# Expert pieces reordered; gathered rows transposed in the loop's first slot; v split by ACT and POOL in the loop's first two slots instead of by DVE

## Chip, cores and metric

One core of a Trainium2 chip runs the whole program in one launch. The metric is device time in microseconds (us) from launch to end. The engines are PE (TensorE, matrix products), DVE (VectorE), ACT (ScalarE), POOL (GpSimd) and SP (SyncE, which issues DMAs). Each works its own instructions in the order written and stops at semaphore waits.

## What is computed

Two transformer layers over x of shape 2 x 1024 x 128 (float32), 16 heads of width 8. Layer 0 keeps the 16 largest scores of each row, sets all other scores to zero (not to minus infinity), and applies softmax. Beside it stands a mixture of experts over the first 1024 tokens.

```python
xn = _layernorm(x)
# layer 0, attention
scores = einsum('bhqd,bhkd->bhqk', q, k) / sqrt(hd)
vals, idx = top_k(scores, 16)
sparse = zeros_like(scores).at[rows, idx].set(vals)
out = einsum('bhqk,bhkd->bhqd', softmax(sparse), v) @ Wo + bo
# layer 0, experts: 8 experts, 256 tokens each
gathered = xn[top_idx.T]
h = gelu(einsum('ecd,edf->ecf', gathered, W1) + b1)
out_e = einsum('ecf,efd->ecd', h, W2) + b2
y = zeros.at[tok].add(out_e * combine_weights[tok, e])
x = x + out + y
# layer 1: ordinary attention, and a linear layer with quantised x and weight
```

## The kernel before

Heads are worked in pairs, one batch at a time: a *slot* is 512 query rows of one head and batch, so a pair of heads makes a *turn* of 8 slots (0 to 7), and layer 0 has 8 turns. The first turn is written out, the other seven are a loop on every engine (`heads`), and three more slots drain the pipeline. A slot i passes through the engines over several slots: PE writes scores (`scores`, L1063, L1064) into two PSUM buffers S, and DVE finds the 16 largest of each row (`first8` L852, `replace` L864, `next8` L858), four groups of 128 rows in a slot. One slot later POOL works out threshold and maximum (`subtrahends`, L522 to L503), and PE brings them into the operands (`rows`). Then PE, ACT and POOL go through eight chunks of keys in three PSUM ring buffers: PE `shifted` (L1088), ACT `masks` (u, L675), PE `masked` (L1095, L1098), ACT `exps` (E, L682), POOL `unchosen` (L541). PE `weigh` sums E times v into the bank pv (L1111), ACT copies it (`copy_sums`, ot, L699), and PE folds it (`gather`, L1120). The keys that were not chosen are summed by PE `unchosen` (L1131) with Vm, which is v in three bfloat16 parts with a column of ones. POOL `numerators`, DVE `reciprocals` (L875) and POOL `divide` (L566) end the slot.

Each turn also works off one expert in six pieces on PE (`expert`, `MOE_SLOT`): m = 0 and 1 make the hidden layer (L1153), m = 2 and 3 the output (L1160, L1162), m = 4 and 5 put the output back to its tokens by a product with `hot`, a weighted one-hot matrix (L1166). They stand in slots 0, 1, 3, 4, 5 and 6. PE goes on past the end of such a slot's work only when ACT has emptied ring 2 (`s_moc`). ACT moves the result (L721: bias added, into `pre`), and the gelu in between goes to and fro: POOL `curve` (L457, L459, L461: square, polynomial, times x), ACT `bend` (tanh, L734), POOL `gelu` (L466, L468). `bend` stands at the end of ACT's slots 1 and 2, ahead of the next slot's `copy_sums`. POOL also makes `hot` (`places`, L479) in slots 3 and 4 and adds the result up (`add_up`, L486) in slots 6 and 7; most of these stand behind `divide` and ahead of the last two `unchosen` of the slot.

Ahead of the loop DVE splits v (`split_values`, L904 to L915), POOL issues the gathers of tokens and of their weights (L435), PE transposes the 2048 gathered rows (L1051) into the score banks, ACT copies them (gT, L670), and PE waits for all of that before it makes the first scores.

Of the kernel before, what the change touches and what calls it, by code (L numbers as in the profile page):

```python
# [72 lines left out]
def build(nc, a, out):  # L73
    with ExitStack() as ctx:
# [9 lines left out]
        def dram(name, shape, dt):  # L84
# [56 lines left out]
              .rearrange("p (k n) -> p k n", k=KC) for t in (x1, xn)]  # L141
        R = sb("R", [P, 2, SEQ])
# [30 lines left out]
        pre, poly, bent = qf, qr[:, 0, :], qr[:, 1, :]  # L173
        summed = qr
# [12 lines left out]

        am = sb("am", [P, TILES * NB])
# [34 lines left out]
        s_Vm = sem("s_Vm")  # L223
# [38 lines left out]
        MOE_SLOT = {0: 0, 1: 1, 3: 2, 4: 3, 5: 4, 6: 5}  # L262
# [135 lines left out]
        def _(pool):  # L398
# [51 lines left out]
            pool.drain()  # L450

            def curve(g, f2):

                wait(pool, s_moc, g * MOE_STEPS + f2 + 1)
                if f2 == 1:
                    wait(pool, s_bent, g * 2 + 1)
                pool.tensor_tensor(poly, pre[:, f2, :], pre[:, f2, :], ALU.mult)  # L457
                pool.drain()  # L458
                pool.tensor_scalar(poly, poly, CUBIC, 1.0, ALU.mult, ALU.add)  # L459
                pool.drain()  # L460
                pool.tensor_tensor(poly, poly, pre[:, f2, :], ALU.mult).then_inc(s_poly, 1)  # L461

            def gelu(g, f2):

                wait(pool, s_bent, g * 2 + f2 + 1)
                pool.tensor_scalar(bent, bent, 1.0, 0.5, ALU.add, ALU.mult)  # L466
                pool.drain()
                pool.tensor_tensor(hT[:, 2 * f2:2 * f2 + 2, :].rearrange("p f c -> p (f c)"), bent, pre[:, f2, :],  # L468
                                   ALU.mult).then_inc(s_hT, 1)

            def places(g, c):
# [7 lines left out]
                pool.tensor_scalar(hot[:, c, :], iota[:, :], at_w[:, 0:1], at_w[:, 1:2], ALU.is_equal, ALU.mult) \  # L479
                    .then_inc(s_hot, 1)  # L480

            def add_up(g, h):

                wait(pool, s_moc, g * MOE_STEPS + h + 5)
                half = ffn_out[:, h * CH:(h + 1) * CH]
                pool.tensor_tensor(half, half, summed[:, h, :], ALU.add).then_inc(s_added, 1)  # L486

            def attention(l):
# [80 lines left out]
                def slot(g, s, first, last):  # L569
# [14 lines left out]
                    if l == 0:  # L584
# [4 lines left out]
                        if s == 3 and not last:  # L589
                            gelu(g, 1)  # L590
                        lagged(2, unchosen, 4)
                        lagged(2, unchosen, 5)
                        lagged(3, divide, g, s, 3)
                        values()
# [27 lines left out]
        def _(act):  # L622
# [44 lines left out]

            for c in range(NCH):
                act.wait_ge(s_gT, c + 1)
                act.copy(gT[:, c * CH:(c + 1) * CH], bank[c]).then_inc(s_gTc, 1)  # L670
            def attention(l):
# [37 lines left out]
                def expert(g, m):  # L709
# [3 lines left out]
                    if m < 2:  # L713
                        if not isinstance(g, int) or g >= 1:

                            wait(act, s_hT, g * 2 + m - 1)
# [12 lines left out]
                def bend(g, f2):  # L729

                    wait(act, s_poly, g * 2 + f2 + 1)
                    if f2 == 1:
                        wait(act, s_hT, g * 2 + 1)
                    act.activation(bent, poly, ACT.Tanh, scale=BEND).then_inc(s_bent, 1)  # L734

                def slot(g, s, first, last):
# [10 lines left out]
                    if l == 0:  # L747
# [5 lines left out]
                        lagged(3, copy_result)  # L753
                        lagged(2, exps, 4)
# [14 lines left out]
                        if s in (1, 2) and not last:  # L769
                            bend(g, s - 1)  # L770
# [43 lines left out]
        def _(dve):  # L814
# [84 lines left out]
            def split_values():  # L899

                left = R[:, :, :].rearrange("p a (t h d) -> p (a t) h d", h=HEADS, d=HD)
                v4 = v_sb[:, :, :].rearrange("p t (h d) -> p t h d", h=HEADS)
                for b in range(BATCH):
                    dve.memset(Vm[b], 0.0)  # L904
                dve.drain()
                for i in range(PARTS):
                    for b in range(BATCH):
                        t = slice(b * KC, (b + 1) * KC)
                        part = Vm[b].rearrange("p k (h i w) -> p k h i w", h=HEADS, i=PARTS)[:, :, :, i, :]
                        if i == 0:  # L910
                            dve.memset(part[:, :, :, HD], 1.0)
                        dve.tensor_copy(part[:, :, :, 0:HD], (v4 if i == 0 else left)[:, t, :, :])
                        if i < PARTS - 1:
                            dve.drain()
                            dve.tensor_tensor(left[:, t, :, :], (v4 if i == 0 else left)[:, t, :, :],  # L915
                                              part[:, :, :, 0:HD], ALU.subtract)
                    dve.drain()
                dve.nop().then_inc(s_Vm, 1)
# [69 lines left out]
            dve.wait_ge(s_vc[0], NCH)  # L988
            split_values()
# [16 lines left out]
        def _(pe):  # L1006
# [40 lines left out]
            pe.wait_ge(s_xg, 16 * CCH)  # L1047
            for c in range(NCH):
# [277 lines left out]
```

## Time and profile before

| | us |
|---|---|
| median of 3 runs | 1643.19 (1640.76 to 1646.29) |
| profiled execution, its own time | 1649.51 |
| its span, first to last instruction | 1647.3 |
| busy in it: PE, DVE, ACT, POOL | 1420.7, 1300.3, 1070.0, 830.0 |
| first L852 of layer 0 (the loop begins on DVE) | 58.12 |
| last step of layer 0's thresholds on POOL (L532) | 1088.34 |

The span is cut by the first DVE instruction of each slot, L852 of group 0; between two such starts lies one slot as DVE sees it. The trace names PE's weight loads PEld; PEclk is TensorE's granted clock as a share of 2.4 GHz, so 0.5 means 1.2 GHz.

### The profile page before, as it was taken

Reading aid. Unit: us, or ns where it says so; the run is one execution under the profiler, and the core shown is the slowest. Engines: PE = TensorE matmul, PEld = TensorE weight load, DVE = VectorE, ACT = ScalarE, POOL = GpSimd, SP = SyncE. Lnnn points to the kernel's source line nnn. Section 1 sums busy time; section 2 is a strip of 40 time slices with the busy share of each in tenths; the row PEclk is TensorE's granted clock in tenths of the full one; section 3 lists DMA queues with packets and bytes.
Section 4 is the critical chain, followed back from the end, with each engine's and each line's share of the span. In section 5 each row is a group of like instructions: output and inputs, shape, how many; then the busy total and the mean of one; then the engine's idle time right before and its main releaser. Section 6 shows DMA issues by size and latency. Waiting matters only on the chain.

```text
span 1647.3 us, 34009 instructions
## 1 busy us (share of the span) xinstructions
PE 1420.7 (86%) x9254; PEld 602.2 (37%) x9254; DVE 1300.3 (79%) x1614; ACT 1070.0 (65%) x2150; POOL 830.0 (50%) x2195
## 2 busy tenths in 40 slices
PE   4489889889879889888888988986789999999998
PEld 2234333334334333334343333333233333333333
DVE  7899989889888888897988987836687777777772
ACT  4166766666666666676666766664357777777775
POOL 6576676576577567567657657650121111111110
PEclk9599989899889889998989988998689999999999
DMA  4200000000000000000000000001200000000000
GB/s 119 80 14 9 22 15 9 10 28 8 10 16 21 10 15 17 15 15 15 17 16 15 9 23 1 1 1 39 75 15 23 22 21 21 21 21 21 21 7 26
DMA packets 26759, 35.70 MB, mean 22 GB/s; under 512 B 4161, under 2 KB 12513, under 8 KB 26594
## 3 DMA queue, kind: packets, MB, share of 16 engines
q1 hardware_dynamic: 25570, 32.61, 6.1%
q0 software_dynamic: 1024, 1.12, 0.3%
q8 instruction: 75, 1.23, 0.3%
q14 instruction: 90, 0.74, 0.2%
HBM read 25.86 MB, written 7.86 MB: 20 GB/s over the span
## 4 chain that ended last, share of the span: by engine, by line
PE 56%; issue 18%; ACT 7%; DVE 7%; POOL 6%; POOLq 5%; DVEq 0%; DMA 0%; ACTq 0%
PE ring L1088 12%; PE pv L1111 11%; PE pv L1120 6%; PE S L1063 6%; PE S L1064 5%; DVE R L864 3%; PE ring L1095 3%; PE ring L1098 3%; ACT E L682 3%; PE pv L1131 2%; PE ring L1166 2%; POOLq L458 1%; ACT u L675 1%; POOL u L541 1%; ACT ot L699 1%
## 5 line engine op out<-in xcount | busy, mean ns | idle before, releaser
L682 ACT ACTIVATE E<-ring 128x512 f32<-128x512 f32 x1024 | 578.9, 610 | 254.4 <-PE ring L1098 221.9
L1088 PE MATMUL ring<-Qop,Kop 99*128 99x512 bf16 x1024 | 388.9, 401 | 57.9 <-ACT Qop L688 28.1
L852 DVE MAX8 top<-S 128x8 f32<-128x1024 f32 x256 | 313.8, 1226 | 131.5 <-PE S L1064 131.3
L854 DVE TENSOR_REDUCE rowmax<-S 128x1 f32<-128x1024 f32 x256 | 310.9, 1217 | 132.3 <-PE S L1064 132.1
L541 POOL TENSOR_SCALAR u<-u 128x512 bf16<-128x512 bf16 x512 | 303.8, 615 | 94.6 <-PE ring L1098 94.1
L675 ACT ACTIVATE u<-ring 128x512 bf16<-128x512 f32 x512 | 307.1, 601 | 45.6 <-PE ring L1088 45.6
L864 DVE MATCH_REPLACE8 R<-top,S 128x1024 f32<-128x1024 f32 x256 | 311.0, 1215 | 0.0
L858 DVE MAX8 top<-R 128x8 f32<-128x1024 f32 x256 | 309.5, 1209 | 0.0
L1111 PE MATMUL pv<-E,Vst 128*32 128x512 f32 x2048 | 279.4, 618 | 0.8 <-ACT E L682 0.7
L1063 PE MATMUL S<-Kop,Qop 72*128 72x512 bf16 x512 | 205.7, 402 | 35.4 <-DVE R L864 22.6
L1088 PEld LDWEIGHTS ring<-Qop,Kop 99*128 99x128 bf16 x1024 | 102.8, 105 | 358.1 <-ACT E L682 198.6
L1095 PE MATMUL ring<-Qop,second 102*128 102x512 bf16 x512 | 211.2, 412 | 0.2
L1098 PE MATMUL ring<-u,neg_ident 128*128 128x512 bf16 x512 | 211.0, 412 | 0.0
L1064 PE MATMUL S<-Kop,Qop 72*128 72x512 bf16 x512 | 205.1, 401 | 0.0
L1120 PE MATMUL pv<-fold,ot 128*128 128x9 f32 x1024 | 138.1, 262 | 59.5 <-ACT ot L699 59.5
L1120 PEld LDWEIGHTS pv<-fold,ot 128*128 128x128 f32 x1024 | 135.2, 204 | 104.9 <-ACT ot L699 102.3
L513 POOL TENSOR_SCALAR sub<-rowmax 128x4 f32<-128x4 f32 x64 | 20.0, 313 | 294.1 <-DVE rowmax L854 294.1
L699 ACT COPY ot<-pv 128x512 f32<-128x512 f32 x128 | 75.7, 591 | 64.0 <-PE pv L1111 64.0
L688 ACT CAST Qop<-ring 6x512 bf16<-6x512 f32 (+1 forms) x128 | 74.0, 578 | 55.1 <-PE ring L1076 53.8
L1063 PEld LDWEIGHTS S<-Kop,Qop 72*128 72x128 bf16 x512 | 50.1, 98 | 133.0 <-issue 61.5
L1095 PEld LDWEIGHTS ring<-Qop,second 102*128 102x128 bf16 x512 | 58.9, 115 | 57.5 <-issue 13.1
L566 POOL TENSOR_TENSOR o_nat<-num,rden 128x32 f32 (+1 forms) x64 | 15.4, 240 | 123.8 <-DVE rden L875 123.8
(183 smaller groups left out, 1353.5 us busy)
## 6 DMA issues: line engine op xcount, KB each, us to landing
Qop<-q_d SPq DMA_DIRECT2D x64, 144.0 KB
Kop<-k_d SPq DMA_DIRECT2D x192, 48.0 KB
yT<-in_L_ffn_W_dram SPq DMA_DIRECT2D x16, 256.0 KB, 3.7
q_d<-parts_q SPq DMA_DIRECT2D x12, 256.0 KB, 3.2
k_d<-parts_k SPq DMA_DIRECT2D x4, 768.0 KB, 5.4
out_dram<-x_sb SPq DMA_DIRECT2D x4, 256.0 KB, 2.7
xn_d<-xn SPq DMA_DIRECT2D x1, 512.0 KB, 3.3
wg<-ffn_combine_weights_dram,idx POOLq DMA_INDIRECT x16, 3.4
```

The source lines that it names most:

```text
L541: pool.tensor_scalar(u[:, par, kc, :], u[:, par, kc, :], 1.0, 0.0, ALU.min, ALU.max).then_inc(s_ones[l], 1)
L675: act.activation(u[:, par, kc, :], ring[kc % 3][:, :], ACT.Relu, scale=-STEEP).then_inc(s_mask[l], 1)
L682: act.activation(E[:, par, kc, :], ring[kc % 3][:, :], ACT.Exp).then_inc(s_E[l], 1)
L852: dve.max(top[:, par, t, 0:8], S[t % 2][:, :]).then_inc(s_m1[l], 1)
L854: dve.tensor_reduce(rowmax[:, par, t:t + 1], S[t % 2][:, :], AX_X, ALU.max).then_inc(s_m2[l], 1)
L858: dve.max(top[:, par, t, 8:16], R[:, t % 2, :]).then_inc(s_m2[l], 1)
L864: dve.match_replace(R[:, t % 2, :], top[:, par, t, 0:8], S[t % 2][:, :], LOW).then_inc(s_mr[l], 1)
L1063: pe.matmul(S[t % 2][:, 0:CH], q, Kop[k][b][0:QROWS, 0:CH], start=True, stop=True)
L1088: pe.matmul(ring[kc % 3][:, :], Kop[k][b][0:KROWS, kc * P:(kc + 1) * P], Qop[k][b][0:KROWS, half * CH:(half + 1) * CH], start=True, stop=True,
L1095: pe.matmul(ring[kc % 3][:, :], second[0:XROWS, :], Qop[k][b][0:XROWS, half * CH:(half + 1) * CH], start=False, stop=False, skip_group_che ...
L1111: m = pe.matmul(pv[32 * j:32 * j + 32, :], Vst[b][:, kc, :], E[:, par, kc, :], start=(kc < 4), stop=(kc >= 4), skip_group_check=True)
L1120: m = pe.matmul(pv[:, t * VW:(t + 1) * VW], ot[:, t * P:(t + 1) * P], fold[:, :], start=True, stop=True)
```

## The change

- `MOE_SLOT`: the pieces m = 2 to 5 go from slots 3, 4, 5, 6 to slots 4, 5, 6, 7.
- ACT makes the square as well (`ACT.Square`, two more activations in m = 0 and in m = 1), POOL's `curve` has two steps instead of three. Each half of the hidden layer has its own buffer for the square, so the two halves need not wait for each other. `summed` moves to the buffer of `pre`.
- ACT `bend` moves from the end of slots 1 and 2 to the middle of slots 2 and 3, behind `copy_result`.
- On POOL the expert steps stand ahead of `divide`. `places` makes half of `hot` at a time, in slots 3 to 6. `add_up` goes to slot 7 and to slot 0 of the next turn.
- The gathered rows are transposed inside slot 0 of the first turn, behind the second group of scores, into ring and pv.
- v is split by ACT (six casts, L684 of the changed kernel) and POOL (four subtractions, L459 of the changed kernel, 128 x 1024 each); DVE only writes the columns of ones and zeros.
- PE no longer waits for Vm and gT ahead of the loop; it waits for Vm at the first use, and for gT at the first expert piece.

```diff
-        MOE_SLOT = {0: 0, 1: 1, 3: 2, 4: 3, 5: 4, 6: 5}
+        MOE_SLOT = {0: 0, 1: 1, 4: 2, 5: 3, 6: 4, 7: 5}
...
+            for i in range(PARTS - 1):
+                for b in range(BATCH):
+                    pool.wait_ge(s_Vpart, 2 * i + b + 1)
+                    pool.tensor_tensor(v_left[b], v_of[b] if i == 0 else v_left[b], Vpart[b][:, :, :, i, 0:HD],
+                                       ALU.subtract).then_inc(s_Vleft, 1)
...
             def curve(g, f2):
                 wait(pool, s_moc, g * MOE_STEPS + f2 + 1)
-                if f2 == 1:
-                    wait(pool, s_bent, g * 2 + 1)
-                pool.tensor_tensor(poly, pre[:, f2, :], pre[:, f2, :], ALU.mult)
+                pool.tensor_scalar(square[:, f2, :], square[:, f2, :], CUBIC, 1.0, ALU.mult, ALU.add)
                 pool.drain()
-                pool.tensor_scalar(poly, poly, CUBIC, 1.0, ALU.mult, ALU.add)
+                pool.tensor_tensor(square[:, f2, :], square[:, f2, :], pre[:, f2, :], ALU.mult).then_inc(s_poly, 1)
...
+                half = slice(h * CH, (h + 1) * CH)
+                pool.tensor_scalar(hot[:, c, half], iota[:, half], at_w[:, 0:1], at_w[:, 1:2], ALU.is_equal, ALU.mult) \
...
+                        if s == 0 and not first:
+                            add_up(g - 1, 1)
                         if s == 1 and not last:
                             curve(g, 0)
                         if s == 2 and not last:
                             gelu(g, 0)
                             curve(g, 1)
+                        if s == 3 and not last:
+                            gelu(g, 1)
                         if s in (3, 4) and not last:
-                            places(g, s - 3)
-                        if s in (6, 7) and not last:
-                            add_up(g, s - 6)
+                            places(g, s - 3, 0)
+                        if s in (5, 6) and not last:
+                            places(g, s - 5, 1)
+                        if s == 7 and not last:
+                            add_up(g, 0)
+                        lagged(3, divide, g, s, 3)
+                        values()
...
+            act.wait_ge(s_vc[0], NCH)
+            act.wait_ge(s_xnd, 16)
+            for b in range(BATCH):
+                value_part(0, b)
+            act.wait_ge(s_gT, 1)
             for c in range(NCH):
-                act.wait_ge(s_gT, c + 1)
-                act.copy(gT[:, c * CH:(c + 1) * CH], bank[c]).then_inc(s_gTc, 1)
+                act.copy(gT[:, c * CH:(c + 1) * CH], (ring + [pv])[c][:, :]).then_inc(s_gTc, 1)
+            for i in range(1, PARTS):
+                for b in range(BATCH):
+                    value_part(i, b)
...
-                            n = act.activation(pre[:, m, f * CAP:(f + 1) * CAP], src[:, f * CAP:(f + 1) * CAP],
-                                               ACT.Identity, bias=b1_sb[:, col])
+                            part = slice(f * CAP, (f + 1) * CAP)
+                            act.activation(pre[:, m, part], src[:, part], ACT.Identity, bias=b1_sb[:, col])
+                            n = act.activation(square[:, m, part], src[:, part], ACT.Square, bias=b1_sb[:, col])
...
                         lagged(3, copy_result)
+                        if s in (2, 3) and not last:
+                            bend(g, s - 2)
...
                         lagged(1, masks, 3)
-                        if s in (1, 2) and not last:
-                            bend(g, s - 1)
...
                         phase1(1)
+                        if first and s == 0:
+                            gathered()
...
-                    pe.wait_ge(s_Vm, 1)
-                    pe.wait_ge(s_gTc, NCH)
-                    pe.wait_ge(s_ph[0], 2 * NCH)
+                    pe.wait_ge(s_vc[0], NCH)
```

PE from the end of the projections to the first scores, first before, then changed (ident with E is the transpose of the gathered rows, Kop with Qop are scores, xnT with yT is the expert piece m = 0).

```order
L1040 MATMUL S<-Wv,xnT 128x128 x16
L1051 MATMUL S<-ident,E 128x128 [waits vc0,s_xg]
L1051 MATMUL S<-ident,E 128x128 x3
```

```order
L1051 MATMUL S<-Wv,xnT 128x128 x16
L1068 MATMUL S<-Kop,Qop 128x512 [waits ld000,s_pad,vc0]
L1069 MATMUL S<-Kop,Qop 128x512
L1068 MATMUL S<-Kop,Qop 128x512
L1069 MATMUL S<-Kop,Qop 128x512
L1151 MATMUL ring<-ident,E 128x128 [waits s_xg,ph0]
L1151 MATMUL ring<-ident,E 128x128 x11
L1151 MATMUL pv<-ident,E 128x128 x4
L1068 MATMUL S<-Kop,Qop 128x512 [waits replaced0]
L1069 MATMUL S<-Kop,Qop 128x512
L1174 MATMUL ring<-xnT,yT 128x256 [waits s_W1,s_gTc]
L1174 MATMUL ring<-xnT,yT 128x256
```

The transposes have moved behind the first four score products.

ACT from the copies of v to the first threshold row, before and changed (x, xn and hot hold the parts and the rest of v; L721 and L748, L749 belong to the expert).

```order
L662 COPY v_sb<-S 128x512 [waits v0] x4
L670 COPY xnT<-S 128x512 [waits s_gT] x4
L721 ACTIVATE qf<-ring,b_sb 128x256 [waits s_mo,p20]
L721 ACTIVATE qf<-ring,b_sb 128x256
L688 CAST Qop<-ring 6x512 [waits thr0]
```

```order
L684 CAST x<-v_sb 128x128x8 [waits s_xnd,vc0]
L684 CAST xn<-v_sb 128x128x8
L692 COPY xnT<-ring 128x512 [waits s_gT]
L692 COPY xnT<-ring 128x512 x2
L692 COPY xnT<-pv 128x512
L684 CAST x<-hot 128x128x8 [waits s_Vleft]
L684 CAST xn<-hot 128x128x8 [waits s_Vleft]
L684 CAST x<-hot 128x128x8 [waits s_Vleft]
L684 CAST xn<-hot 128x128x8 [waits s_Vleft]
L748 ACTIVATE qf<-ring,b_sb 128x256 [waits s_mo,p20]
L749 ACTIVATE qr<-ring,b_sb 128x256
```

Four casts, each waiting for a subtraction of POOL, now stand ahead of the first expert piece.

ACT in the loop, from the end of slot 1 to the middle of slot 2, before and changed (qr is the polynomial, ot the copy of pv).

```order
L682 ACTIVATE E<-ring 128x512 [waits A0]
L251 REGISTER_ALU
L675 ACTIVATE u<-ring 128x512 [waits D0]
L251 REGISTER_ALU
L734 ACTIVATE qr<-qr 128x512 [waits s_poly]
L699 COPY ot<-pv 128x512 [waits pv0]
```

```order
L725 COPY ot<-pv 128x512 [waits pv0]
L708 ACTIVATE E<-ring 128x512 [waits A0]
L256 REGISTER_ALU
L701 ACTIVATE u<-ring 128x512 [waits D0]
L708 ACTIVATE E<-ring 128x512 [waits A0]
L256 REGISTER_ALU
L701 ACTIVATE u<-ring 128x512 [waits D0]
L733 COPY res<-pv 128x144 [waits num0,res0]
L256 REGISTER_ALU
L759 ACTIVATE qr<-qr 128x512 [waits s_poly]
```

The tanh now stands behind the copy of pv and of the result instead of ahead of them.

## Rows read from the trace of the kernel before

**Rows 1.** Waits: who waited for whom, us in total, times, longest.

```profile
DVE top L852 <- PE S L1064: 131.3, 100, 5.0
...
PE pv L1120 <- ACT ot L699: 59.5, 60, 4.2
...
ACT qr L734 <- POOL qr L461: 25.4, 15, 3.2
```

**Rows 2.** Stretches, cut at DVE's slot starts: length; PE, PEld, DVE, ACT, POOL; PEclk; DMA.

```profile
160.82:174.71 13.89, 12.16 (x94) 5.11 (x94) 13.89 (x18) 10.63 (x22) 8.67 (x25) 1.00 0.06 22
174.71:954.08 779.37, 672.53 (x4631) 288.71 (x4632) 675.09 (x818) 513.34 (x1020) 517.19 (x1286) 0.92 0.05 15
...
463.67:478.56 14.89, 12.00 (x92) 5.02 (x92) 13.98 (x18) 10.70 (x21) 10.92 (x28) 1.00 0.02 5
478.56:499.19 20.63, 16.05 (x102) 7.50 (x102) 14.20 (x19) 11.38 (x23) 16.07 (x33) 0.83 0.09 28
499.19:515.32 16.13, 14.84 (x102) 6.47 (x102) 14.09 (x18) 10.43 (x22) 12.26 (x28) 0.89 0.00 0
515.32:530.67 15.35, 13.99 (x96) 5.86 (x96) 14.10 (x18) 10.71 (x22) 10.95 (x31) 1.00 0.06 21
530.67:545.71 15.04, 13.70 (x96) 5.69 (x96) 14.01 (x19) 10.65 (x22) 9.43 (x26) 1.00 0.01 2
545.71:561.57 15.86, 12.23 (x91) 5.04 (x92) 13.97 (x19) 10.29 (x21) 9.46 (x26) 0.96 0.08 24
```

**Rows 3.** Timeline at the end of slot 2: start, us, engine; in brackets idle before, releaser.

```profile
479.66 1.26 POOL L461 TENSOR_TENSOR qr<-qr,qf 128x512 f32<-128x512 f32 x1
...
480.96 0.63 ACT L734 ACTIVATE qr<-qr 128x512 f32<-128x512 f32 x1 [3.17 <-POOL qr L461]
...
482.12 1.87 PE L1120 MATMUL pv<-fold,ot 128*128 128x9 f32 x8 [4.20 <-ACT ot L699]
```

**Rows 4.** Timeline where the loop turns, from slot 7 to slot 0.

```profile
560.23 0.58 PE L1063 MATMUL S<-Kop,Qop 72*128 72x512 bf16 x1 [2.42 <-DVE R L864]
...
561.57 1.23 DVE L852 MAX8 top<-S 128x8 f32<-128x1024 f32 x1 [1.89 <-PE S L1064]
```

**Rows 5.** Timeline of the loop's start in layer 0, and in layer 1.

```profile
44.46 2.94 SPq L345 DMA_DIRECT2D Kop<-k_d  x3
...
52.67 3.68 PE L1051 MATMUL S<-ident,E 128*128 128x128 f32 x16 [14.76 <-DMA E<-xn_d,idx]
...
58.12 1.23 DVE L852 MAX8 top<-S 128x8 f32<-128x1024 f32 x1 [3.28 <-PE S L1064]
...
65.76 1.02 POOL L448 COPY wcol<-wg 128x2 f32<-128x2 f32 x8 [2.63 <-DMA wg<-ffn_combine_weights_dram,idx]
...
66.72 0.94 POOL L449 MEMSET wout<- 128x1024 f32 x1
...
70.96 1.22 DVE L852 MAX8 top<-S 128x8 f32<-128x1024 f32 x1
...
1155.87 2.80 SPq L345 DMA_DIRECT2D Kop<-k_d  x3
...
1165.35 7.07 DVE L854 TENSOR_REDUCE rowmax<-S 128x1 f32<-128x1024 f32 x6 [9.33 <-PE S L1064]
```

**Rows 6.** Groups by shape, count, busy, mean ns: loop, start, gathers early, gathers late.

```profile
L479 POOL TENSOR_SCALAR hot<-iota,at_w 128x1024 f32<-128x1024 f32 x14 | 53.2, 3801 | 2.5 <-issue 2.5
...
L461 POOL TENSOR_TENSOR qr<-qr,qf 128x512 f32<-128x512 f32 x14 | 17.7, 1265 | 2.1
...
L721 ACT ACTIVATE qf<-ring,b_sb 128x256 f32<-128x256 f32 x28 | 11.8, 471 | 6.3 <-PE ring L1153 6.3
...
L662 ACT COPY v_sb<-S 128x512 f32<-128x512 f32 x4 | 2.0, 610 | 0.0
...
L435 POOL DMA_INDIRECT wg<-ffn_combine_weights_dram,idx x3 | 5.1, 1710 | 0.9 <-issue 0.9
L435 POOL DMA_INDIRECT E<-xn_d,idx x2 | 2.8, 1400 | 0.6 <-issue 0.6
...
L435 POOL DMA_INDIRECT wg<-ffn_combine_weights_dram,idx x6 | 5.7, 944 | 1.8 <-issue 1.8
```

More of the change, by code:

```diff
@@ L141, in build @@
               .rearrange("p (k n) -> p k n", k=KC) for t in (x1, xn)]
+        Vpart = [Vm[b].rearrange("p k (h i w) -> p k h i w", h=HEADS, i=PARTS) for b in range(BATCH)]
+        v_of = [v_sb[:, b * KC:(b + 1) * KC, :].rearrange("p t (h d) -> p t h d", h=HEADS) for b in range(BATCH)]
         R = sb("R", [P, 2, SEQ])
@@ L172, in build @@
         W2b = yT[:, 1, :].rearrange("p (c d) -> p c d", c=FFC)
-        pre, poly, bent = qf, qr[:, 0, :], qr[:, 1, :]
-        summed = qr
+        pre, square = qf, qr
+        summed = qf
         hT = wout[:, SRC:SRC + FFC * CAP].rearrange("p (f c) -> p f c", f=FFC)
@@ L185, in build @@
         hot = sb("hot", [P, 2, SRC])
+        v_left = [hot[:, b, :].rearrange("p (t h d) -> p t h d", h=HEADS, d=HD) for b in range(BATCH)]
         am = sb("am", [P, TILES * NB])
@@ L714, in expert @@
                         if not isinstance(g, int) or g >= 1:
-                            wait(act, s_hT, g * 2 + m - 1)
+                            wait(act, s_added, g * 2 + m - 1)
                         for f in range(2):
@@ L731, in bend @@
                     wait(act, s_poly, g * 2 + f2 + 1)
-                    if f2 == 1:
-                        wait(act, s_hT, g * 2 + 1)
-                    act.activation(bent, poly, ACT.Tanh, scale=BEND).then_inc(s_bent, 1)
+                    act.activation(square[:, f2, :], square[:, f2, :], ACT.Tanh, scale=BEND).then_inc(s_bent, 1)
                 def slot(g, s, first, last):
@@ L897, in attention, with value_sums @@
                 heads(dve, slot)
-            def split_values():
-                left = R[:, :, :].rearrange("p a (t h d) -> p (a t) h d", h=HEADS, d=HD)
-                v4 = v_sb[:, :, :].rearrange("p t (h d) -> p t h d", h=HEADS)
+            def value_sums():
                 for b in range(BATCH):
[L904 to L918, printed above, removed]
+                    part = Vm[b].rearrange("p k (h i w) -> p k h i w", h=HEADS, i=PARTS)
+                    dve.memset(part[:, :, :, 0, HD], 1.0)
+                    m = dve.memset(part[:, :, :, 1:PARTS, HD], 0.0)
+                m.then_inc(s_Vone, 1)
             def finish(l):
@@ L1044, in _ @@
             project(0)
-            pe.wait_ge(s_xg, 16 * CCH)
-            for c in range(NCH):
-                pe.wait_ge(s_vc[0], c + 1)
-                for k in range(QT):
-                    m = pe.transpose(bank[c][:, k * P:(k + 1) * P], xg[:, QT * c + k, :], ident[:, :])
-                m.then_inc(s_gT, 1)
             def attention(l):
@@ L1125, in unchosen @@
                 def unchosen(g, s, i, par, b, lag):
+                    if isinstance(i, int) and i in (0, 2):
+                        pe.wait_ge(s_Vpart, PARTS * 2 - 1 + i // 2)
+                        pe.wait_ge(s_Vone, 1)
                     wait(pe, s_ones[l], KC * (i + 1))
@@ L1135, in unchosen, with gathered @@
                     m.then_inc(s_res[l], 1)
+                def gathered():
+                    pe.wait_ge(s_ph[0], 2 * NCH)
+                    pe.wait_ge(s_xg, 16 * CCH)
+                    for c in range(NCH):
+                        for k in range(QT):
+                            n = pe.transpose((ring + [pv])[c][:, k * P:(k + 1) * P], xg[:, QT * c + k, :], ident[:, :])
+                    n.then_inc(s_gT, 1)
                 def expert(g, m, i):
@@ L1148, in expert @@
                         wait(pe, s_moc, g * MOE_STEPS + 4)
-                        wait(pe, s_hot, g * 2 + 2)
+                        wait(pe, s_hot, g * 4 + 2)
+                    if m == 5:
+                        wait(pe, s_hot, g * 4 + 4)
                     if m < 2:
```

29 lines of the change are left out of this document (15 added, 14 removed).

## The prediction, made before the run

> **What bounds the kernel now.** Start with the waits [rows 1]. DVE, whose three passes over the scores are the longest chain in layer 0, waits 131.3 us for scores; PE waits 59.5 us for ACT's copy ot; ACT waits 25.4 us for POOL's polynomial, up to 3.2 us at a time. These are links of one chain. Then cut the span at DVE's slot starts [rows 2]. The shortest slot shown, slot 7 of the written-out first turn, takes 13.89 us with DVE busy throughout: that is DVE's floor, and that slot has neither an expert piece nor a loop turn. Slot 6 of the loop, with a piece, takes 15.04. Six turns of the loop take 779.37 us, 129.9 each, against eight floors of 111.1. So a turn has 18.8 us over DVE's floor, and the question is in which slots. In the turn shown, slot 3 alone takes 20.63 us and slot 4 16.13, and in both TensorE's clock is granted less than fully (0.83 and 0.89). The timeline ahead of slot 3's stall gives the cause [rows 3]: POOL ends the polynomial at 480.92, ACT has stood still for 3.17 us at the tanh, the copy ot stands behind the tanh on ACT, PE stands still for 4.20 us at L1120, and the scores that DVE needs stand behind that on PE. After the stall the eight products of L1120 take 1.87 us and the clock of the slot is at its lower level, 1.2 GHz, for part of the time. The last view is the loop's turn [rows 4]: PE stands still for 2.42 us although the replace it is put down to is older, and DVE for 1.89 us. Slot 7 carries that, 15.86 us without an expert piece.
>
> **The loop, part by part, for one turn.** Each slot is set against the clean ones of rows 2, 13.89 us without a piece, 15.04 us with one.
>
> Slots 2 and 3: the tanh goes behind the two copies of a later slot, by when POOL's polynomial, begun a slot earlier, is long done. The 3.17 us of ACT's wait and PE's 4.20 us go [rows 3], and slot 3 loses its expert piece too. What is late next is DVE itself. I put slot 2 at 14.2 and slot 3 at 14.7 (before 14.89 and 20.63), a little over the floor, since POOL's pieces of these slots now stand ahead of the last `unchosen`: -0.7 and -5.9.
>
> Slots 4 to 6: they hold pieces before and after. Before, one `hot` of 3.80 us [rows 6] stood in slot 3 and another in slot 4; halves of 1.9 us now spread over four slots. In slot 3 POOL still has gelu, half of `hot` and `divide` ahead of `unchosen`, so its thresholds for slot 4 may come late by some 0.5 us. Slot 4 15.5, slot 5 15.05, slot 6 unchanged: -0.6, -0.3 and 0.
>
> Slot 7: it had no piece, and that slack covered part of the gap where the loop turns. With m = 5 in it the slot is a 15.04 and pays the gap of 2.42 [rows 2, 4] on top: 17.5 against 15.86, +1.6. This is the cost of the new `MOE_SLOT`.
>
> Slots 0 and 1: two more activations of 256 columns, 0.47 us each or 0.9 us a slot at most [rows 6], stand ahead of E and of the release of ring 2. They take the room of short waits; I take 0.2 a slot, between 0 and 0.9: +0.4. POOL's square goes, at no gain, since POOL is not late there. The additions and the shorter polynomial are hidden by the wait for `divide`, whose operand comes late from DVE.
>
> Sum: -0.7 - 5.9 - 0.6 - 0.3 + 1.6 + 0.4 = -5.5 us a turn, over seven turns of the loop -38.5. For the written-out turn I take 0, because its stall is short: of the 15 waits in rows 1 it has one.
>
> **The start of the loop.** Before, DVE's first slot begins at 58.12, held by the transposes behind the gathers, which begin at 52.67 [rows 5]. Now it is held by the load of Q and K. In layer 1 DVE begins 9.48 us after the issue of Kop (1165.35 - 1155.87); the same from 44.46 gives 53.9 [rows 5], 4.2 us earlier. The transposes, 3.68 us, and their copies then fit between score groups: PE would otherwise wait for DVE to free S. But slot 1 does not start earlier. At the end of slot 0 PE waits for ACT to empty m = 0, and ACT now has four casts ahead of it, each behind a subtraction on POOL. The chain: POOL's gathers, five of which took 1.71 and 1.40 us beside DVE's split, take 0.94 us as the later ones do [rows 6], which saves 3 x 0.77 + 2 x 0.46 = 3.2 us, so the memset that ended at 67.66 [rows 5] ends at 64.5. Four subtractions of 1024 columns at twice 1.265 us [rows 6] make 10.1: 74.6. The last cast, 1024 columns at 2.0 us for four copies of 512 [rows 6], takes 1.0: 75.7. Four activations of m = 0 take 1.7: 77.4. Scores and DVE's start take another 1.1: slot 1 starts at 78.5 instead of 70.96 [rows 5], 7.5 us later, and DVE idles for some 11 us in between. Later slots don't win this back, since DVE is their floor. No row shows a subtraction of this shape with a bfloat16 operand. Below, the 128 x 512 row as it is, 1.27 us each, makes it +2.5; above, the row of `hot`, 3.80 us each, with gathers no faster than before, makes it +15.8. I take 10.1 for four, since L461 is the same operation.
>
> A rule speaks against this move. The Trainium skill, "GPSIMD Engine Reference", section 3.1, gives a two-input elementwise operation on 2048 float32 as 4497 ns on GpSimd against 2293 ns on VectorE, and section 4.1 would leave such work on VectorE. L461 shows a similar rate. By an estimate from that page four subtractions take 9.0 us and the time would be 1 us lower.
>
> **Sum.** -38.5 + 7.5 = -31 us. The profiled execution took 1649.51 us (span 1647.3), 0.4% over the median of the three runs, 1643.19; in its own terms the changed kernel takes 1618.5, and on the median's 1612.
>
> **Rivals.**
> *The clock recovers.* If PE is no longer stopped in slot 2, the lower level may vanish from slots 2 to 5 altogether: then 13.89, 13.89, 15.04 and 15.04, -1.0 - 6.7 - 1.1 - 0.3, with +1.6 -7.5 a turn, -53 in seven, and 1598 with the start; with the cheap start 1593. For it: 0.83 stands in the very slot with the stall [rows 2]. Against it: the loop's turn stays.
> *The clock stays low.* Only ACT's own wait goes, 25.4 us [rows 1], since half-speed stretches come whatever the cause; slot 7 costs 11 (7 x 1.6) and the start 7.5: -7, 1636. For it: slot 4 had 0.89 with PE busy for 14.84 of 16.13 us [rows 2], with no stall like slot 3's. The Trainium skill, "TensorE: Matmul & The Clock Gate", section "A second HAM failure mode: psum-queue depth-cycling", says that short idles between groups of products alone make the clock swing; by that rule the low stretches stay, as slot 4's 0.89 would have it.
> *A dear start.* The subtractions take 3.8 us each and the gathers don't speed up: -38.5 + 15.8, 1620.
> *Slower.* POOL's pieces now stand ahead of `divide` and of the last four `unchosen`, which the next slot's thresholds follow on POOL; PE's `rows`, and behind it the last scores of the slot, wait for those. If the thresholds come late in the five slots 3 to 7 by L us beyond what I have taken, a turn costs 5 L. At L = 0.9 the gain of 31 us is gone; at 1.5, 7 x 7.5 = 52 us make it 1664. For it: POOL is busy for 16.07 of 20.63 us in slot 3 [rows 2], and there it is filled. Against it: in slots 6 and 7 it has over 5 us to spare.
>
> **How the numbers follow.** The forecast has 0.52, the clock that recovers 0.15, the clock that stays low 0.14, the dear start 0.10, the slower one 0.09. 1612 us is the forecast's time. About 0.3% (5 us) is what a measurement of this kernel can tell from no change, so faster means under 1638. The forecast, the dear start, the recovering clock and half of the low clock (1636 lies at that edge) are faster: 0.84. The rest of the low clock and a slower case of small L are the same: 0.08. Slower 0.08. The range goes from 1592 (recovering clock, cheap start) to 1638 (low clock), which leaves out the slower case and a part of each of the two clock cases.
>
> **What would show it.** In the waits, L759 (the tanh) no longer waits for POOL's polynomial. Slot 3 near 14.7 us and slot 7 near 17.5. First slot on DVE at 53.9, the second at 78.5, and DVE waiting about 11 us between them for PE, PE for ACT's L749, ACT's cast for POOL. POOL's subtractions near 2.5 us. A PE that waits for POOL's thresholds in slots 3 to 7 would make the prediction wrong, and so would a clock below 0.9 in slot 3 without a stall ahead of it.

## The result and the profile after

The changed kernel takes 1590.93 us (median of four runs, 1584.22 to 1593.75), the kernel before 1644.17 beside it: a ratio of 0.9672 (95% interval 0.9637 to 0.9708), 53 us less. The forecast was 31 us less, and the time lies 1 us below its range. The profiled execution is the fastest of the four (1584.22, span 1582.4), so the two traces differ by 65 us where the medians differ by 53; sizes below that come from traces are that much on the large side. Three executions among those of the experiments and of the kernel before took 1799 to 2360 us at a granted clock of 0.54 to 0.73; all times and ratios below are of the other ones.

The waits of the changed kernel, as in [rows 1]. The tanh (now L759) no longer appears among them, and DVE's wait for scores has fallen from 131.3 to 81.9 us, of which 24 stand in the start (10.37 + 13.69, below).

```profile
DVE top L877 <- PE S L1069: 81.9, 66, 13.7
...
POOL o_nat L574 <- DVE rden L900: 69.3, 75, 6.7
...
PE pv L1125 <- ACT ot L725: 24.8, 60, 0.7
```

The row in the middle has a counterpart that the prediction didn't look at. Before, POOL waited for DVE's reciprocals at `divide` for more than twice as long (both rows include layer 1, with 53.5 us each; in layer 0 the wait went from 123.5 to 15.8 us):

```profile
POOL o_nat L566 <- DVE rden L875: 176.9, 121, 5.3
```

Stretches of the changed kernel, cut as in [rows 2]: the six turns, and slots 0 and 2 to 7 of one of them.

```profile
182.78:901.84 719.06, 638.66 (x4632) 275.36 (x4633) 672.33 (x818) 519.38 (x1045) 510.81 (x1308) 0.98 0.05 16
423.17:438.29 15.12, 14.14 (x98) 6.14 (x96) 14.14 (x18) 11.40 (x24) 9.57 (x26) 0.89 0.00 1
...
452.53:466.42 13.89, 12.27 (x95) 5.29 (x95) 13.89 (x18) 11.16 (x23) 10.22 (x26) 1.00 0.02 5
466.42:480.72 14.30, 13.16 (x92) 4.92 (x91) 13.98 (x19) 10.27 (x22) 11.96 (x30) 0.88 0.09 24
480.72:495.39 14.67, 13.52 (x102) 6.19 (x102) 14.00 (x19) 10.20 (x22) 12.47 (x32) 1.00 0.05 17
495.39:510.11 14.72, 13.39 (x102) 6.20 (x102) 13.99 (x18) 10.32 (x22) 10.64 (x29) 1.00 0.07 22
510.11:525.14 15.03, 13.70 (x96) 5.71 (x96) 14.00 (x18) 10.64 (x22) 10.50 (x28) 1.00 0.00 1
525.14:542.45 17.31, 13.55 (x96) 5.69 (x97) 14.09 (x18) 10.87 (x22) 9.58 (x26) 1.00 0.07 22
```

A turn has gone from 129.9 to 119.8 us (719.06 / 6), and the clock in it from 0.92 to 0.98. Of the 24 slots 2 to 5 of these six turns, 13 had a clock of 0.91 or less before, and 3 have one after (slot 3 of the turn shown, slot 4 of the last two turns). By slot, mean of the six turns:

| slot | 0 | 1 | 2 | 3 | 4 | 5 | 6 | 7 |
|---|---|---|---|---|---|---|---|---|
| before | 16.87 | 14.87 | 15.59 | 20.35 | 15.56 | 15.63 | 15.04 | 15.97 |
| after | 15.40 | 14.23 | 13.89 | 13.96 | 15.07 | 14.72 | 15.03 | 17.54 |
| forecast of the difference | +0.2 | +0.2 | -0.7 | -5.9 | -0.6 | -0.3 | 0 | +1.6 |
| difference | -1.5 | -0.6 | -1.7 | -6.4 | -0.5 | -0.9 | 0 | +1.6 |

Timeline of the changed kernel at the end of slot 2, the place of [rows 3]:

```profile
464.14 1.27 POOL L467 TENSOR_TENSOR qr<-qr,qf 128x512 f32<-128x512 f32 x1
...
465.37 0.24 POOL L574 TENSOR_TENSOR o_nat<-num,rden 128x32 f32 x1
465.49 0.61 ACT L725 COPY ot<-pv 128x512 f32<-128x512 f32 x1
465.58 3.49 POOL L549 TENSOR_SCALAR u<-u 128x512 bf16<-128x512 bf16 x6
...
466.15 1.06 PE L1125 MATMUL pv<-fold,ot 128*128 128x9 f32 x8 [0.40 <-ACT ot L725]
...
467.71 0.96 PE L1139 MATMUL pv<-x,u 128*128 x32
...
468.88 0.63 ACT L759 ACTIVATE qr<-qr 128x512 f32<-128x512 f32 x1
```

The polynomial (L467) ends ahead of ACT's copy instead of after it, `divide` (L574) finds its reciprocal ready, and POOL's u (L549) begin 13.05 us after the slot's start on DVE (452.53). Before, the same place on POOL reads:

```profile
475.48 0.24 POOL L566 TENSOR_TENSOR o_nat<-num,rden 128x32 f32 x1 [2.18 <-DVE rden L875]
475.70 0.62 POOL L466 TENSOR_SCALAR qr<-qr 128x512 f32<-128x512 f32 x1
...
480.90 2.92 POOL L541 TENSOR_SCALAR u<-u 128x512 bf16<-128x512 bf16 x5
```

There u began 17.23 us after the slot's start (463.67): behind 2.18 us of waiting, the steps, and the square that ACT makes now.

The start of the changed kernel, against [rows 5]:

```profile
54.93 1.23 DVE L877 MAX8 top<-S 128x8 f32<-128x1024 f32 x1 [10.37 <-PE S L1069]
...
64.36 1.02 POOL L453 COPY wcol<-wg 128x2 f32<-128x2 f32 x8 [4.21 <-DMA wg<-ffn_combine_weights_dram,idx]
...
69.04 2.19 POOL L459 TENSOR_TENSOR hot<-v_sb,x 128x1024 f32<-128x1024 f32 x1 [2.77 <-issue]
...
77.76 1.23 ACT L684 CAST xn<-hot 128x1024 bf16<-128x1024 f32 x1 [0.94 <-POOL hot L459]
...
80.48 0.61 PE L1068 MATMUL S<-Kop,Qop 72*128 72x512 bf16 x1 [17.61 <-ACT qr L749]
...
81.55 1.23 DVE L877 MAX8 top<-S 128x8 f32<-128x1024 f32 x1 [13.69 <-PE S L1069]
```

DVE begins 3.2 us earlier, and its slot 1 10.6 us later than before (70.96).

### The profile page after: what moved, and what is told of

Its sections match the earlier page's. It is cut to its first block, busy times and chain, and to the rows that moved or that the text cites. A ratio compares the mean times of both kernels' runs of the same rounds, so it can differ in the third digit from the quotient of the medians.

```text
span 1582.4 us, 34089 instructions
## 1 busy us (share of the span) xinstructions
PE 1376.9 (87%) x9254; PEld 583.9 (37%) x9254; DVE 1285.5 (81%) x1604; ACT 1083.9 (68%) x2188; POOL 827.8 (52%) x2231
## 3 DMA queue, kind: packets, MB, share of 16 engines
q0 software_dynamic: 1024, 1.12, 0.4%
## 4 chain that ended last, share of the span: by engine, by line
PE 62%; issue 13%; ACT 11%; POOL 7%; POOLq 4%; DVE 2%; DVEq 0%; ACTq 0%
PE pv L1116 14%; PE ring L1093 13%; PE S L1068 6%; PE pv L1125 6%; PE S L1069 6%; ACT E L708 4%; PE ring L1100 4%; PE ring L1103 4%; POOL u L549 3%; ACT u L701 3%; PE pv L1139 2%; PE ring L1187 2%; ACT ot L725 1%; PE ring L1081 1%; POOL E L440 1%
## 5 line engine op out<-in xcount | busy, mean ns | idle before, releaser
L1093 PE MATMUL ring<-Qop,Kop 99*128 99x512 bf16 x1024 | 377.9, 390 | 58.4 <-ACT Qop L714 28.1
L877 DVE MAX8 top<-S 128x8 f32<-128x1024 f32 x256 | 313.1, 1223 | 82.1 <-PE S L1069 81.9
L549 POOL TENSOR_SCALAR u<-u 128x512 bf16<-128x512 bf16 x512 | 304.0, 611 | 129.1 <-PE ring L1103 128.5
L1068 PE MATMUL S<-Kop,Qop 72*128 72x512 bf16 x512 | 201.5, 393 | 58.7 <-DMA Kop<-k_d 21.9
L1100 PE MATMUL ring<-Qop,second 102*128 102x512 bf16 x512 | 200.7, 392 | 0.2
L1103 PE MATMUL ring<-u,neg_ident 128*128 128x512 bf16 x512 | 200.1, 391 | 0.0
L1069 PE MATMUL S<-Kop,Qop 72*128 72x512 bf16 x512 | 199.6, 390 | 0.0
L1125 PEld LDWEIGHTS pv<-fold,ot 128*128 128x128 f32 x1024 | 126.0, 193 | 69.6 <-ACT ot L725 68.5
L1125 PE MATMUL pv<-fold,ot 128*128 128x9 f32 x1024 | 129.9, 254 | 24.8 <-ACT ot L725 24.8
L1116 PEld LDWEIGHTS pv<-E,Vst 128*32 128x32 f32 x2048 | 40.9, 109 | 90.8 <-issue 87.7
```

The source lines that it names most:

```text
L549: pool.tensor_scalar(u[:, par, kc, :], u[:, par, kc, :], 1.0, 0.0, ALU.min, ALU.max).then_inc(s_ones[l], 1)
L877: dve.max(top[:, par, t, 0:8], S[t % 2][:, :]).then_inc(s_m1[l], 1)
L1068: pe.matmul(S[t % 2][:, 0:CH], q, Kop[k][b][0:QROWS, 0:CH], start=True, stop=True)
L1093: pe.matmul(ring[kc % 3][:, :], Kop[k][b][0:KROWS, kc * P:(kc + 1) * P], Qop[k][b][0:KROWS, half * CH:(half + 1) * CH], start=True, stop=True,
L1100: pe.matmul(ring[kc % 3][:, :], second[0:XROWS, :], Qop[k][b][0:XROWS, half * CH:(half + 1) * CH], start=False, stop=False, skip_group_che ...
L1116: m = pe.matmul(pv[32 * j:32 * j + 32, :], Vst[b][:, kc, :], E[:, par, kc, :], start=(kc < 4), stop=(kc >= 4), skip_group_check=True)
```

## Experiments

"Order" means the place of POOL's expert steps ahead of `divide`. Times are medians; the kernel before ran at 1642.4 to 1645.3 beside them.

### Taking single edits back from the changed kernel

**The tanh.**

```diff
-                        if s in (2, 3) and not last:
-                            bend(g, s - 2)
...
+                        if s in (1, 2) and not last:
+                            bend(g, s - 1)
```

> The changed kernel with ACT's tanh put back to the end of slots 1 and 2; all else as changed. Theory: the stall before was ACT waiting at the tanh for POOL's polynomial, and POOL's pieces ahead of divide (and one step fewer) already bring the polynomial 2 to 3 us earlier, so either remedy nearly does: a wait of 0 to 1 us at the tanh in slot 2, a stall of PE under 2 us, 0 to +2 us a turn, 1591 to 1606 us. Rival: the tanh's place on ACT alone decides: slot 3 is back near 20 us, +5 to +8 a turn, 1626 to 1650.

1603.85 us, ratio 0.9755 (0.972 to 0.979). Forty of the 53 us stay with the tanh where it was, and ACT still doesn't wait for POOL at it. What the other 13 are isn't shown; slot 2 rises by 0.7 us, and slot 0, which varies between turns, by 1.7.

**The order**, with the tanh left in its new place; and **both**.

```diff
+                        lagged(3, divide, g, s, 3)
+                        values()
                         if s == 0 and not first:
                             add_up(g - 1, 1)
...
                             add_up(g, 0)
-                        lagged(3, divide, g, s, 3)
-                        values()
```

> The changed kernel with POOL's expert steps put back behind divide and the copy of v; all else as changed. Theory: the tanh asks for the polynomial a slot later, so POOL may be late by microseconds: within 5 us of 1591. Rival: the order on POOL gives the gain by bringing thresholds and the last u in time: +2 to +4 us a turn, 1605 to 1620.

1636.7 us, 0.9966 (0.9935 to 0.9997): 46 of the 53 us are lost, more than either expectation had, though the tanh stands behind both copies. Its waits show who is late now:

```profile
POOL o_nat L574 <- DVE rden L900: 184.4, 121, 5.3
...
ACT res L733 <- PE pv L1139: 28.0, 22, 2.0
...
PE pv L1139 <- POOL u L549: 17.6, 15, 1.5
```

PE stands still for POOL's u at the sum of the keys not chosen (L1139), and ACT's next copy behind that. Slots 3 and 4 take 16.2 and 17.6 us (means of six turns).

> Both of the two edits taken back together (tanh at the end of slots 1 and 2, POOL's steps behind divide); MOE_SLOT, the square on ACT, the split hot and the start stay as changed. Theory: ACT's wait at the tanh comes back, shorter by the one POOL step of 1.04 us that is left out: about 2 us in slot 2, a stall of PE of about 3 us there, and with it the low clock in slots 2 to 5 and 0: +5 to +8 us a turn, 1626 to 1647. Rival: the gain is in the new MOE_SLOT and the split of hot, which this run keeps: under 1605.

1641.01 us, 0.9959 (0.9938 to 0.998). So without the order the tanh's place is worth next to nothing: 1641.0 us with the old place, 1636.7 with the new one, whose runs spread from 1632 to 1649. The prediction's theory, that the tanh's place gives the gain, fell with these three.

**The start.** DVE splits v and the transposes stand ahead of the scores, as before.

```diff
+            dve.wait_ge(s_vc[0], NCH)
+            split_values()
-            value_sums()
...
-                        if first and s == 0:
-                            gathered()
```

> The changed loop with the start as before: DVE splits v, PE transposes the gathered rows ahead of the first scores. Theory: the new start costs, since slot 1 began 10.6 us later in the trace (81.55 against 70.96): 8 to 10 us faster than the changed kernel, 1581 to 1583. Rival: the delay is won back later in the first turn, or the earlier first scores count: within 3 us of 1591.

1581.64 us, 0.9602 (0.9568 to 0.9636): the new start costs 9.3 us.

**The square on POOL.**

```diff
+                pool.tensor_tensor(square[:, f2, :], pre[:, f2, :], pre[:, f2, :], ALU.mult)
+                pool.drain()
                 pool.tensor_scalar(square[:, f2, :], square[:, f2, :], CUBIC, 1.0, ALU.mult, ALU.add)
...
-                            n = act.activation(square[:, m, part], src[:, part], ACT.Square, bias=b1_sb[:, col])
```

> The changed kernel with the square back on POOL (three steps in curve, one activation per half on ACT). Theory: the square is no part of the gain: ACT's two more activations sit in the room of short waits and POOL has room: within 4 us of 1591. Rivals: the squares on ACT cost 0.9 us a slot, then 12 us faster, 1579; or POOL's longer curve pushes thresholds late, 7 to 15 us slower.

1600.53 us, 0.9744 (0.9711 to 0.9776): on ACT the square is worth some 10 us here. ACT's wait for PE at the copy of the sum of L1139 rises from 5.5 to 10.8 us.

**The pieces** in slots 3 to 6 again.

```diff
-        MOE_SLOT = {0: 0, 1: 1, 4: 2, 5: 3, 6: 4, 7: 5}
+        MOE_SLOT = {0: 0, 1: 1, 3: 2, 4: 3, 5: 4, 6: 5}
```

> The changed kernel with MOE_SLOT as before: pieces m = 2 to 5 in slots 3 to 6, none in slot 7. By the prediction slot 7 costs 1.6 us a turn with a piece, and slot 3 is a 13.89 without and a 15.04 with one: slot 7 falls from 17.5 to 15.9, slot 3 rises from 13.9 to 15.0, together -0.5 us a turn or about -4 in seven: 1588 us. Rival (the move is needed: the second half of gelu stands in slot 3 and m = 2 waits for it there): slot 3 comes to 16.5 us or more, and the time to 1600 or more. A third way, as with m = 5 left out: what slot 7 gains comes back in the next slot 0, and the time is 1595.

1654.17 us, 1.0062 (1.004 to 1.0084), 63 us more than the changed kernel. Slot 3 comes to 19.2 us and slot 6 to 18.6 (from 13.96 and 15.03), while slot 7 falls to 16.1. PE waits for the second half of gelu (L1181) and of `hot` (L1187):

```profile
PE ring L1181 <- POOL wout L474: 16.7, 8, 2.3
...
PE ring L1187 <- POOL hot L486: 16.2, 8, 2.1
```

**`hot` made whole** in slots 3 and 4.

```diff
-                pool.tensor_scalar(hot[:, c, half], iota[:, half], at_w[:, 0:1], at_w[:, 1:2], ALU.is_equal, ALU.mult) \
+                pool.tensor_scalar(hot[:, c, :], iota[:, :], at_w[:, 0:1], at_w[:, 1:2], ALU.is_equal, ALU.mult) \
```

> The changed kernel with hot made whole again, 128 x 1024 in slots 3 and 4, instead of halves in slots 3 to 6; it stands ahead of divide as in the changed kernel. Theory (POOL's lateness is what costs): 1.9 us more on POOL in slots 3 and 4 are partly covered by its wait for the reciprocals; slots 3 and 4 rise by some 0.5 to 1 us each, the time to 1596 to 1605. Rival (the wait covers it wholly): slots 3 and 4 as in the changed kernel, 1591 within 4 us.

1614.72 us, 0.9826 (0.9799 to 0.9852): 24 us. Slot 4 pays most, 17.1 instead of 15.1 us; slots 0 and 5 rise by 1.3 and 0.5, and slot 3 stays at DVE's floor. The timeline from slot 3's steps on POOL into slot 4 shows the mechanism most plainly: a later `hot`, later u, PE that waits for them, and ACT that waits for PE:

```profile
610.93 3.80 POOL L485 TENSOR_SCALAR hot<-iota,at_w 128x1024 f32<-128x1024 f32 x1 [0.18 <-issue]
...
615.09 2.92 POOL L548 TENSOR_SCALAR u<-u 128x512 bf16<-128x512 bf16 x5
...
616.33 1.01 PE L1136 MATMUL pv<-x,u 128*128 x32 [2.00 <-POOL u L548]
...
617.38 0.28 ACT L730 COPY res<-pv 128x144 f32<-128x144 f32 x1 [2.15 <-PE pv L1136]
```

**Most of m = 5 left out**: four products of unit matrices take its place, so half of the experts' result is missing.

```diff
-                        for c in range(2):
+                        for c in range(4 if m == 5 else 0):
+                            n = pe.matmul(ring[2][:, c * P:(c + 1) * P], identb[:, :], identb[:, :], start=True, stop=True)
+                        for c in range(2 if m == 4 else 0):
```

> The changed kernel without the real product of piece m = 5 in slot 7: four products of the unit matrix, 0.2 us, stand in its place, so half of the experts' result is left out. Theory A: the piece in slot 7 costs what the sum said, and slot 7 falls from 17.3 to about 15.9: 10 us faster, 1581, slot 0 unchanged at 15.8. Theory B: slot 0 became cheaper (17.5 to 15.8 us) because PE, with a piece in slot 7, is busier ahead of the loop's turn and falls to the lower clock for less time after it: then slot 0 goes back to about 17.5 and the two cancel, 1591 to 1594.

1588.17 us, 0.9659 (0.962 to 0.9698), no different from the changed kernel. Slot 7 falls by 0.9 us and the next slot 0 rises by as much or more. What slot 0 depends on stays open: in the trace of the kernel before it varies from 13.9 to 18.0 us between turns.

### Adding single edits to the kernel before

**The order alone.**

```diff
                         lagged(2, unchosen, 5)
-                        lagged(3, divide, g, s, 3)
-                        values()
                         if s == 1 and not last:
                             curve(g, 0)
...
                             add_up(g, s - 6)
+                        lagged(3, divide, g, s, 3)
+                        values()
```

> The kernel before, with one edit: on POOL the expert steps (polynomial, gelu, hot, additions) stand ahead of divide. All else is as before: tanh at the end of ACT's slots 1 and 2, square on POOL, hot whole in slots 3 and 4, pieces in slots 0, 1, 3, 4, 5, 6, start as before. Theory (it is POOL's order that counts: steps behind divide are late by POOL's wait for DVE's reciprocals): ACT's tanh hardly waits for POOL any more (before: 25.4 us), slot 3 falls from about 20.5 to 17 us or less, and the time comes to 1600 to 1620 us. Rival (the order helps only together with the halved hot and the moved pieces, since slot 3 now holds gelu, a whole hot of 3.8 us and a piece): slot 3 stays over 19 us and the time over 1632.

1595.4 us, 0.9694 (0.967 to 0.9717). Two moved lines give 49 us. Tanh, `hot`, pieces and start are those of before, and so are the work and its amount. Its waits and its six turns:

```profile
POOL o_nat L566 <- DVE rden L875: 103.1, 91, 5.3
...
PE pv L1120 <- ACT ot L699: 33.6, 60, 1.8
...
ACT qr L734 <- POOL qr L461: 1.0, 2, 0.8
```

```profile
175.50:914.94 739.44, 644.31 (x4554) 280.35 (x4633) 674.13 (x818) 511.24 (x1021) 514.60 (x1284) 0.95 0.05 16
```

POOL's wait at `divide` loses 74 us, now filled with the steps, and ACT's wait at the tanh 24. Slot 3 falls from 20.35 to 16.5 us. At the end of slot 2, in the turn like that of [rows 3]:

```profile
464.66 0.24 POOL L566 TENSOR_TENSOR o_nat<-num,rden 128x32 f32 x1
464.87 2.92 POOL L541 TENSOR_SCALAR u<-u 128x512 bf16<-128x512 bf16 x5
...
468.36 1.06 PE L1131 MATMUL pv<-x,u 128*128 x32
```

`divide` doesn't wait, u begin 14.46 us after the slot's start on DVE (450.41; before 17.23, in the changed kernel 13.05), and PE doesn't wait for them at L1131.

**The tanh alone**; POOL's second gelu, which needs it, goes behind two `unchosen`.

```diff
+                        lagged(2, unchosen, 4)
+                        lagged(2, unchosen, 5)
                         if s == 3 and not last:
                             gelu(g, 1)
-                        lagged(2, unchosen, 4)
-                        lagged(2, unchosen, 5)
...
+                        if s in (2, 3) and not last:
+                            bend(g, s - 2)
...
-                        if s in (1, 2) and not last:
-                            bend(g, s - 1)
```

> The kernel before, with the tanh's move alone: bend stands behind copy_result in slots 2 and 3, and on POOL the second gelu, which waits for it, two unchosen later in slot 3. POOL's other expert steps stay behind divide; all else is as before. The prediction's reason (ACT's copy ot stands behind a tanh that waits for POOL; 5.9 us of slot 3 go with it): 7 times -5 to -6.6 us, 1598 to 1609. Theory (POOL's order decides; with the order as before the tanh's place is worth nothing, as between the two kernels with the order taken back): ACT's wait for POOL is gone, but PE waits for POOL's u instead, and the time stays over 1632.

1642.03 us, 0.9967 (0.9947 to 0.9987). The prediction's main term, tried alone, gives 3.3 us. Slot 3 still takes 20.7 us. Its timeline at the end of slot 2:

```profile
477.43 1.27 POOL L461 TENSOR_TENSOR qr<-qr,qf 128x512 f32<-128x512 f32 x1
...
478.67 3.50 POOL L541 TENSOR_SCALAR u<-u 128x512 bf16<-128x512 bf16 x6
...
480.00 1.76 PE L1131 MATMUL pv<-x,u 128*128 x32 [2.12 <-POOL u L541]
...
481.79 0.28 ACT L707 COPY res<-pv 128x144 f32<-128x144 f32 x1 [3.00 <-PE pv L1131]
...
482.76 1.23 DVE L852 MAX8 top<-S 128x8 f32<-128x1024 f32 x1 [2.89 <-PE S L1064]
```

The stop of 4.20 us at L1120 [rows 3] is gone (PE waits 0.40 us there), and PE stops a few instructions later, at L1131, for u. In the kernel before these two ran side by side: while PE stood at L1120 for the tanh, POOL made the u that L1131 needed, so the waits named only the first. The shorter stop costs nearly as much: behind it the score products L1063 take 0.59 and 0.60 us, later in the slot 0.39; the clock of slot 3 is 0.83 as before, and DVE waits there 2.89, 1.63 and 1.25 us for scores, against 5.04 and 1.25 before.

**Order, square and start** on the loop of before, the start being the last one below (with ACT's last two casts a slot earlier).

```diff
-        MOE_SLOT = {0: 0, 1: 1, 4: 2, 5: 3, 6: 4, 7: 5}
+        MOE_SLOT = {0: 0, 1: 1, 3: 2, 4: 3, 5: 4, 6: 5}
...
+                            places(g, s - 3)
+                        if s in (6, 7) and not last:
+                            add_up(g, s - 6)
...
+                        if s in (1, 2) and not last:
+                            bend(g, s - 1)
```

> The kernel with the order on POOL alone moved, and on top only the square on ACT (with its own buffers) and the start of the kernel whose last two subtractions stand in slots 1 and 2. Tanh, pieces, whole hot and additions stand in the slots of the kernel before. If order, square and start carry the whole gain, the parts add up: 1595.4 for the order, -5.5 for the start (second turn at 169.95 instead of 175.50), 0 to -10 for the square: 1580 to 1590, as good as the best kernel so far (1580.3). Rival (tanh, halved hot and moved pieces together are worth something of their own): 1590 or more. Slot 7 is expected near 16 and slot 3 near 16.5 or less.

1599.66 us, 0.97 (0.9667 to 0.9734), against 1580.3 with the full loop. So tanh, halved `hot` and moved pieces are worth some 19 us together, once the order is there. That square and start add nothing here to the order's 1595.4 was not expected; slot 3 is longer in the first turns (18.8, 18.2, 17.9 us), and why stays open.

### A better start

**POOL's first two subtractions ahead of its wait for the gathered weights**, ACT's last two casts behind the first expert piece.

```diff
+            v_rest(0)
             pool.wait_ge(s_wg, 16 * CCH)
...
+                        if first and s == 0:
+                            for b in range(BATCH):
+                                value_part(2, b)
```

> The changed kernel with the start put in another order: POOL's first two subtractions go into its wait for the gathered weights, and ACT makes the last two casts behind the first expert piece instead of ahead of it. Theory: what delays slot 1 is the piece m = 0 standing on ACT behind the casts and these behind POOL, so slot 1 begins at 68.8 to 70 us instead of 81.6: 11 to 13 us faster than the changed kernel, 1578 to 1580, and a few us faster than with the start of before. Rival: thresholds of slot 0 on POOL become the next limit, 73.8 at the earliest: then 6 to 8 us faster.

1583.59 us, 0.9628 (0.9588 to 0.9668). Slot 1 starts at 68.0 instead of 81.55, but lasts 16.87 us: the last two subtractions stand ahead of its thresholds on POOL, as the rival expected.

**These two behind the thresholds of slots 1 and 2.**

```diff
                         lagged(1, subtrahends)
+                        if first and s in (1, 2):
+                            v_rest(1, [s - 1])
```

> The kernel with the reordered start (first two subtractions ahead of the wait for the gathered weights), and in addition the last two subtractions of POOL behind the thresholds of slots 1 and 2 of the first turn, and ACT's casts of them in its slots 2 and 3. There slot 1 of the first turn took 16.87 us, since the thresholds stood behind the subtractions. Theory: slot 1 falls to 14.2 us, the second turn starts at 169 instead of 171.6, and the time is some 2.5 us under that kernel's 1583.6. Rival (the subtractions only move the delay, since POOL's u of the same slots stand behind them): slots 2 and 3 of the first turn rise by as much as slot 1 falls, and the second turn starts at 171.5 or later.

1580.32 us, 0.9606 (0.9585 to 0.9628). That is no different from the changed loop with the start of before (1581.64 us, 0.9602), so even the best new start only gives back what the change's start had cost. Slot 1 takes 14.47 us, and the second turn starts at 169.95 (171.64 with the step ahead of it, 182.78 in the changed kernel).

## Why the prediction was wrong where it was

**The account.** With the start of before, the order alone gives -49 (1644.4 to 1595.4), the other edits of the loop on top -14 (to 1581.6), the new start +9 (to 1590.9): -53. For the loop that is about -9.0 us a turn by the medians ((1581.6 - 1644.5) / 7). The forecast had -38.5 for the loop, -5.5 a turn, and +7.5 for the start.

**The step that failed** is the one on slots 2 and 3: "The 3.17 us of ACT's wait and PE's 4.20 us go", put down to the tanh's move, and "What is late next is DVE itself". The stall at L1120 does go with the tanh's move, but its time doesn't. What is late next, if only the tanh moves, is not DVE but POOL's u at L1131, with 2.12 us on PE and 3.00 on ACT; slot 3 stays at 20.7 us, and the move alone gives 3.3 us instead of the 46 that the term for slots 2 and 3 had (7 x 6.6). It was another edit that carried the gain. The order ends the polynomial early enough for a tanh in either place, and u early enough for L1131. The prediction had the order among its risks ("Slower"), as work ahead of `divide` that could come late, and the wait at `divide` only as a cover for the additions and the shorter polynomial; it didn't read the row that gives its size, 176.9 us (123.5 in layer 0), nor look at what stood behind it, the steps and the u. That rival named the right resource with the wrong sign: POOL is filled in slot 3, as the whole `hot` shows (+24 us), but the order gives it room there. That the forecast had the loop faster is luck in so far as an edit that it took for a risk, and not for a gain, stood in the same change.

**Sizes.** Six turns of the traces show -10.0 us a turn instead of -5.5. Slot 3 ended near DVE's floor, not 0.8 us over it; slots 0 and 1, for which 0.4 us was charged for the squares, gained 2.1, with the clock of the turns at 0.98 instead of 0.92 (the order alone brings slot 1 to 14.2 us; slot 0 stays open); slots 2 and 5 gained 1.6 us more than forecast. The rival of the recovering clock comes nearest: it had -53 in seven turns, and its slots 2 to 5 (13.89, 13.89, 15.04, 15.04) are within 0.4 us of the means. It isn't wholly right, as slot 0 and slot 3 of the turn shown have 0.89 and 0.88, the latter with no stop of PE over 0.51 us in the slot ahead of it. A clock below 0.9 in slot 3 without a stall is what the prediction had named as a sign against itself; it stands in one of the six turns. By the rule cited for the other clock rival (the Trainium skill, "TensorE: Matmul & The Clock Gate", section "A second HAM failure mode: psum-queue depth-cycling") the low stretches would have stayed; of the 24 slots above, 13 with a low clock have become 3, so the trace agrees for a part of them only.

"POOL's square goes, at no gain": taking it back costs 9.6 us on the changed kernel. The prediction looked for POOL's lateness in slots 0 and 1, but the square of the second half stood in slot 2. That this one is what costs is likely and not shown: with the square back, slots 3 and 4 rise by 0.6 and 0.5 us, and slot 0, which varies, by 0.8.

**Right in mechanism.** Slot 7 pays the loop's turn on top of its piece, 17.54 us (forecast 17.5), though without the products of m = 5 it fell by only 0.9 of the 1.6 us put down to them. That this is a cost of the new `MOE_SLOT` is only half of it: with halved `hot` and the later tanh the old slots are worse by 63 us. The start works as described, with +10.6 us at slot 1 instead of +7.5: POOL stood idle for 2.77 us ahead of its first subtraction and 4.21 us (before 2.63) for the gathered weights, while four subtractions took 8.8 us instead of 10.1. By the medians the new start costs 9.3 us. The estimate from the page (the Trainium skill, "GPSIMD Engine Reference", section 3.1), 9.0 us, was the nearer one.

## What to carry to other kernels

Where an engine waits in order for another's result, look at what stands behind that wait, and who needs it: moving ready work ahead of the wait cost two lines here and gave 49 us. A stall that the trace names may hide a second one that runs beside it, so ask of the removed wait what the waiting engine needs a few instructions later, and when that is ready. Edits can depend on each other (the old slots with halved `hot` and the later tanh, and the new slots with a whole `hot`, were both dearer than all of them together), so undo them singly and together before judging one.

## What the runs showed of the hardware that was not expected

- POOL's halves of `hot`, 128 x 512, take 2.09 us each, so two are 0.4 us more than the whole of 3.80.
- Subtractions on 128 x 1024 with a bfloat16 operand take 2.19 to 2.22 us, less than twice the 1.265 us of a product of half the size [rows 6].
- Ahead of POOL's first subtraction behind the copies of weights and the memset the trace has 2.77 us of idle time for which it shows no releaser, in the changed kernel and in the one with the first two subtractions moved, there ahead of the third.
